# A transformer block on eight cores: the largest weight found by TensorE and VectorE, low halves of h by VectorE, biases loaded elsewhere, new orders

### Which function is being tuned?

```python
def fp4_quant_dequant(x):                      # blocks of 16 along the last dim
    scale = max(abs(block)) / 6.0              # at least 1e-12
    q = GRID[searchsorted(MID, abs(block / scale))] * sign(block) * scale
def fp4_linear(x, w):
    return einsum('bsk,nk->bsn', fp4_quant_dequant(x), fp4_quant_dequant(w))

x = x + attention(layernorm(x), ctx_1024, ctx_1024, w_q, b_q, w_k, b_k, w_v, b_v, w_o, b_o)
n = layernorm(x)
h = silu(fp4_linear(n, w_gate)) * fp4_linear(n, w_up)      # 512 -> 1408
x = x + fp4_linear(h, w_down)                              # 1408 -> 512
```

### What does the change do?

The maximum of a group over the 128 partitions no longer comes from GpSimd's all-reduce. TensorE transposes the column (or two) of per-partition maxima into a tp bank, VectorE reduces the row to one number per column, and TensorE multiplies it, broadcast over 128 columns, with a small identity, which puts it on every partition; VectorE reads it there. That takes three more fills of the tp banks. VectorE, not GpSimd, subtracts the low halves of h. The two broadcast bias loads go from ScalarE's queue to SyncE's, b_v ahead of w_v and b_o behind unit 6. The orders on all five queues are new, those of the squares, halves and fills too.

```diff
-        gmax_done, gmax_shared = sem("gmax_done"), sem("gmax_shared")
+        gmax_done, gmax_top, gmax_shared = sem("gmax_done"), sem("gmax_top"), sem("gmax_shared")
...
             sp.dma_start(wq, wqT).then_inc(ld_wq, 16)
+            sp.dma_start(bv, b_v.partition_broadcast(CTX)).then_inc(ld_bv, 16)
             sp.dma_start(wv, wvT).then_inc(ld_wv, 16)
...
             for u in range(0, 7):
                 load_unit(u)
+            sp.dma_start(bo[:, :], b_o.partition_broadcast(P)).then_inc(ld_bo, 16)
             sp.dma_start(wo[:, :, :], woT).then_inc(ld_wo, 16)
...
-            def share_max(k):
-                pool.wait_ge(gmax_done, k + 1)
-                columns = 1 if k == DOWN else 2
-                nc.gpsimd.partition_all_reduce(wmax_all[:, k, 0:columns], wmax[:, k, 0:columns], P,
-                                               bass.bass_isa.ReduceOp.max).then_inc(gmax_shared, 1)
...
-            def h_low(n):
-                low_half(pool, nc.gpsimd, "h", n)
...
             x_root(0)
             x_root(1)
-            add_bias(0)
-            add_bias(1)
-            add_bias(2)
-            add_bias(3)
             w_over_scale(0)
             w_over_scale(1)
-            share_max(0)
             w_over_scale(2)
+            add_bias(0)
             w_times_scale(0)
             w_over_scale(3)
+            w_low(0)
+            add_bias(1)
             w_times_scale(1)
-            w_low(0)
+            add_bias(2)
+            w_low(1)
             w_over_scale(4)
-            w_low(1)
+            w_times_scale(2)
+            add_bias(3)
             w_over_scale(5)
-            w_times_scale(2)
             w_low(2)
             w_times_scale(3)
-            share_max(1)
             w_low(3)
             w_over_scale(6)
...
+            def turn_largest(k):
+                name, columns = ("m", k), 1 if k == DOWN else 2
+                pe.wait_ge(gmax_done, k + 1)
+                next_bank(name)
+                nc.tensor.transpose(bank_of(name)[0:columns, 0:P], wmax[:, k, 0:columns], ident[:, :]) \
+                    .then_inc(turned, 1)
+
+            def spread_largest(k):
+                name, columns = ("m", k), 1 if k == DOWN else 2
+                pe.wait_ge(gmax_top, k + 1)
+                nc.tensor.matmul(bank_of(name)[:, P:P + columns], wtop[0:columns, k:k + 1].to_broadcast([columns, P]),
+                                 ident[0:columns, 0:columns], start=True, stop=True).then_inc(gmax_shared, 1)
...
             spread_v()
             queries(0)
+            turn_largest(0)
             queries(1)
+            spread_largest(0)
             queries(2)
             queries(3)
...
-            def load_broadcasts():
-                act.dma_start(bv, b_v.partition_broadcast(CTX)).then_inc(ld_bv, 16)
-                act.dma_start(bo[:, :], b_o.partition_broadcast(P)).then_inc(ld_bo, 16)
...
             x_layernorm(0)
-            load_broadcasts()
             x_layernorm(1)
+            x_layernorm(2)
             copy_x(0)
-            x_layernorm(2)
             x_layernorm(3)
             copy_x(1)
             copy_x(2)
             copy_x(3)
             w_squares(0)
             copy_values()
+            copy_queries(0)
             w_squares(1)
-            copy_queries(0)
             copy_queries(1)
+            copy_queries(2)
             w_high(0)
-            copy_queries(2)
+            copy_queries(3)
             w_squares(2)
             w_high(1)
-            copy_queries(3)
+            exps(0)
             w_squares(3)
-            exps(0)
-            w_high(2)
-            w_squares(4)
             copy_probs(0, 0, 0)
             copy_probs(0, 0, 1)
             copy_probs(0, 1, 0)
+            w_high(2)
             copy_probs(0, 1, 1)
+            exps(1)
+            w_squares(4)
             w_high(3)
-            exps(1)
-            w_squares(5)
+            copy_att(0)
             copy_probs(1, 0, 0)
             copy_probs(1, 0, 1)
+            exps(2)
             copy_probs(1, 1, 0)
-            exps(2)
+            copy_probs(1, 1, 1)
+            copy_probs(2, 0, 0)
+            exps(3)
+            copy_probs(2, 0, 1)
+            copy_probs(2, 1, 0)
+            w_squares(5)
+            copy_probs(2, 1, 1)
+            copy_att(1)
...
+            def top_weights(k):
+                name, columns = ("m", k), 1 if k == DOWN else 2
+                wait_turned(dve, name)
+                nc.vector.tensor_reduce(wtop[0:columns, k:k + 1], bank_of(name)[0:columns, 0:P], AX.X, ALU.max) \
+                    .then_inc(gmax_top, 1)
+
             def weight_scales(k):
 
                 columns = 1 if k == DOWN else 2
                 top, inv, up, up6, floor = [t[:, k, 0:columns] for t in (wmax_all, winv, wsc, wsc6, wfloor)]
-                step = 7 * k
+                step = 6 * k
+                name = ("m", k)
                 dve.wait_ge(gmax_shared, k + 1)
-                nc.vector.tensor_scalar(top, top, 2.0 ** -60, 2.0 ** 100, ALU.max, ALU.min).then_inc(scale_step, 1)
-                dve.wait_ge(scale_step, step + 1)
+                nc.vector.tensor_scalar(top, bank_of(name)[:, P:P + columns], 2.0 ** -60, 2.0 ** 100, ALU.max, ALU.min) \
+                    .then_inc(free[FILL[name][0]], 1)
+                wait_copied(dve, name)
                 nc.vector.tensor_scalar(top.bitcast(I32), top.bitcast(I32), EXP_BITS, None, ALU.bitwise_and) \
                     .then_inc(scale_step, 1)
+                dve.wait_ge(scale_step, step + 1)
+                nc.vector.tensor_scalar(inv, top, 1.0 / W_TOP, None, ALU.mult).then_inc(scale_step, 1)
                 dve.wait_ge(scale_step, step + 2)
-                nc.vector.tensor_scalar(inv, top, 1.0 / W_TOP, None, ALU.mult).then_inc(scale_step, 1)
-                dve.wait_ge(scale_step, step + 3)
                 nc.vector.reciprocal(up, inv).then_inc(scale_step, 1)
                 if k == DOWN:
                     dve.wait_ge(h_step, 4)
                     nc.vector.tensor_tensor(out_inv[:, :], inv, h_inv[:, :], ALU.mult).then_inc(scale_step, 1)
                 else:
                     nc.vector.tensor_scalar(gu_inv[:, k, :], inv, 1.0 / UP, None, ALU.mult).then_inc(scale_step, 1)
-                dve.wait_ge(scale_step, step + 5)
+                dve.wait_ge(scale_step, step + 4)
                 nc.vector.tensor_scalar(up6, up, -SIXTH, None, ALU.mult).then_inc(scale_step, 1)
                 nc.vector.tensor_scalar(floor, up, -FLOOR, None, ALU.mult).then_inc(scale_step, 1)
-                dve.wait_ge(scale_step, step + 7)
+                dve.wait_ge(scale_step, step + 6)
...
+            def h_low(n):
+                low_half(dve, nc.vector, "h", n)
...
             add_key_bias()
             w_maxima(0)
             w_divide(0)
-            w_maxima(1)
             w_inverse(0)
             add_value_bias()
+            w_maxima(1)
             w_maxima(2)
             w_divide(1)
+            w_round(0)
             w_maxima(3)
             w_inverse(1)
-            w_round(0)
+            w_maxima(4)
             largest_weights(0)
+            w_maxima(5)
+            top_weights(0)
+            w_maxima(6)
             w_rounded(0)
             w_divide(2)
-            w_maxima(4)
+            w_divide(3)
             w_inverse(2)
-            w_divide(3)
-            w_maxima(5)
+            w_divide(4)
             weight_scales(0)
...
```

More of the change, by code:

```diff
@@ L427, in _ @@
             load_unit(12)
+            y_turn(0)
             w_turn(8)
@@ L440, in _ @@
             w_turn(13)
+            w_turn(14)
+            w_turn(15)
             h_turn(0)
-            w_turn(14)
+            w_turn(16)
             h_turn(1)
-            w_turn(15)
             h_turn(2)
             h_turn(3)
-            w_turn(16)
             h_turn(4)
@@ L543, in _ @@
             w_over_scale(7)
+            y_root(0)
             w_over_scale(8)
             w_over_scale(9)
-            y_root(0)
             w_times_scale(4)
+            w_over_scale(10)
+            w_low(4)
             w_times_scale(5)
             y_over_scale(0)
-            w_low(4)
-            w_over_scale(10)
+            w_low(5)
+            w_times_scale(6)
             y_root(1)
[L553 to L556, removed]
             w_times_scale(7)
             w_low(6)
-            y_over_scale(1)
+            y_times_scale(0)
             w_low(7)
             y_root(2)
+            y_over_scale(1)
+            y_low(0)
             w_times_scale(8)
-            w_times_scale(9)
             w_low(8)
             y_times_scale(1)
-            w_times_scale(10)
+            y_root(3)
             y_over_scale(2)
             y_low(1)
-            y_root(3)
+            w_times_scale(9)
+            w_over_scale(11)
+            y_over_scale(3)
             w_low(9)
+            w_over_scale(12)
             y_times_scale(2)
+            w_over_scale(13)
+            y_low(2)
+            w_times_scale(10)
```

(299 more changed lines are left out.)

147 lines of the change are left out of this document (38 added, 109 removed), and 36 rows, old and new, of tables (FILL_ORDER, HALF_ORDER, SQUARE_ORDER).

### What does the profiler show before the change?

How to read it: one execution, slowest core, us unless ns; L and a number is a source line. 1 busy time by engine, 2 the same in 40 slices (tenths; PEclk the granted TensorE clock), 3 DMA queues, 4 the chain that set the end, 5 groups by cost and what they waited for, 6 DMA issues and landing times.

```text
span 262.6 us, 2398 instructions; the slowest of 8 cores (255.6 to 262.6 us)
## 1 busy us (share of the span) xinstructions
PE 191.0 (73%) x768; PEld 102.5 (39%) x768; DVE 163.9 (62%) x270; ACT 86.5 (33%) x125; POOL 156.1 (59%) x106
## 2 busy tenths in 40 slices
PE   7298997005387938996989559893856889957694
PEld 7192742003265614644644224341332334533231
DVE  2207860915899445788979656966289889274204
ACT  1400430034274132635554242530133633541100
POOL 6104710099660292679888867830697999898600
PEclk9955999755798668677599959999879999999979
DMA  5999992003440040004595789100046245655414
GB/s 151 319 280 330 262 306 121 1 0 68 92 80 2 0 81 0 1 8 93 99 229 123 167 168 235 25 17 0 0 79 115 48 81 105 118 99 111 90 38 160
DMA packets 54835, 28.25 MB, mean 108 GB/s; under 512 B 50779, under 2 KB 50907, under 8 KB 54312
## 3 DMA queue, kind: packets, MB, share of 16 engines
q1 hardware_dynamic: 54304, 27.69, 43.9%
q10 hardware_dynamic: 520, 0.42, 0.8%
HBM read 14.48 MB, written 1.05 MB: 59 GB/s over the span
## 4 chain that ended last, share of the span: by engine, by line
POOL 29%; DMA 20%; issue 17%; PE 13%; DVE 13%; ACT 4%; SPq 2%; DVEq 0%; ACTq 0%; POOLq 0%
POOL half L368 13%; DMA gu<-half 9%; POOL w_raw L173 8%; POOL w_raw L196 7%; DMA dnT<-in_wvT 7%; PE tp L717 4%; PE sc L742 3%; ACT half L364 3%; PE sc L662 2%; DVE w_amax L155 2%; PE sc L685 2%; DVE w_raw L184 2%; DMA dnT<-half 2%; DMA w_raw<-in_ffn_w 2%; DVE w_raw L190 1%
## 5 line engine op out<-in xcount | busy, mean ns | idle before, releaser
L730 PE MATMUL tp<-gu,xT 128*128 128x512 f16 (+1 forms) x288 | 64.6, 384 | 18.9 <-DVE w_raw L1240 17.9
L368 POOL TENSOR_TENSOR half<-w_raw,half 128x1024 f16<-128x1024 f32 (+1 forms) x23 | 46.9, 2041 | 16.6 <-ACT half L364 9.3
L730 PEld LDWEIGHTS tp<-gu,xT 128*128 128x128 f16 x288 | 29.0, 103 | 54.8 <-issue 28.4
L173 POOL TENSOR_TENSOR w_raw<-w_raw,w_rec 128x1024 f32<-128x1024 f32 (+1 forms) x17 | 31.8, 1876 | 21.8 <-DVE w_rec L168 14.8
L364 ACT ACTIVATE half<-w_raw 128x1024 f16<-128x1024 f32 (+1 forms) x23 | 23.3, 1017 | 58.5 <-POOL w_raw L196 35.9
L184 DVE SCALAR_TENSOR_TENSOR w_raw<-sq,w_raw 128x1024 f32<-128x1024 f32 (+1 forms) x23 | 26.7, 1162 | 19.9 <-ACT sq L179 19.9
L742 PE MATMUL sc<-dnT,gu 128*128 128x512 f16 x132 | 31.0, 395 | 8.6 <-DMA gu<-half 7.1
L179 ACT ACTIVATE sq<-w_raw 128x1024 f32<-128x1024 f32 (+1 forms) x23 | 22.7, 988 | 33.3 <-DVE w_raw L190 16.2
L196 POOL TENSOR_TENSOR w_raw<-w_raw,w_amax 128x1024 f32<-128x1024 f32 (+1 forms) x17 | 31.8, 1877 | 2.1 <-DVE w_amax L1151 2.1
L685 PE MATMUL sc<-kbd,qT 128*128 128x308 f32 x32 | 14.6, 624 | 21.6 <-ACT qT L872 17.5
L190 DVE SCALAR_TENSOR_TENSOR w_raw<-sq,w_raw 128x1024 f32<-128x1024 f32 (+1 forms) x23 | 26.8, 1164 | 0.2
(11 more groups left out here) (93 smaller groups left out, 243.4 us busy)
## 6 DMA issues: line engine op xcount, KB each, us to landing
w_raw<-in_ffn_w SPq DMA_DIRECT2D x16, 512.0 KB, 21.7
x_res<-in_x SPq DMA_DIRECT2D x2, 512.0 KB, 5.2
dnT<-in_wkT SPq DMA_DIRECT2D x1, 1024.0 KB, 10.0
gu<-in_wqT SPq DMA_DIRECT2D x1, 1024.0 KB, 12.7
dnT<-in_wvT SPq DMA_DIRECT2D x1, 1024.0 KB, 17.8
wo<-in_woT SPq DMA_DIRECT2D x1, 1024.0 KB, 28.4
out<-x_res SPq DMA_DIRECT2D x4, 256.0 KB, 2.1
gu<-half SPq DMA_TRANSPOSE x17, 4.3
```

The lines of the kernel that those rows point to most:

```text
L173: nc.gpsimd.tensor_tensor(blocks(u.values[n]), blocks(u.values[n]), per_block(u.rec[n]), ALU.mult) \
L368: engine.tensor_tensor(halves_of(kind, n, 1), whole_of(kind, n), halves_of(kind, n, 0), ALU.subtract) \
L730: last = nc.tensor.matmul(bank_of(name)[:, 0:width], yT[:, a, c, t * P:(t + 1) * P], gu[:, units_[0]:units_[-1] + 1, :, w, c * P:(c + 1) * P],
```

### How long did it take before?

| | |
|---|---|
| time, median of 3 runs | 266.48 us (265.94 to 267.61) |
| profiled execution, its own time | 264.46 us |
| its span on the slowest core | 262.6 us (cores: 255.6 to 262.6) |
| mean granted TensorE clock, die 0 and die 1 | 0.804 and 0.852 |
| TensorE busy | 191.0 us, 73% |
| VectorE busy | 163.9 us, 62% |
| ScalarE busy | 86.5 us, 33% |
| GpSimd busy | 156.1 us, 59% |
| GpSimd, low halves (23) | 46.9 us |
| GpSimd, all-reduce over partitions (3) | 1.1 us busy, 23.5 us idle just before them |
| VectorE, first rounding pass over 128x1024 f32, mean | 1.16 us |
| TensorE, first product of the scores starts | 61.87 us |
| chain that ended last | GpSimd 29%, DMA 20%, issue 17%, PE 13%, DVE 13% |

### What was predicted before the run?

GpSimd's in-order queue was taken as the bound where the change acts. Gains of 14 + 8 + 10 (gaps) + 3 (low halves) = 35 us, less 1 for detours, gave 34 and so 232 us, range 221 to 246.

### Did it help?

The edit saved 7.0% of the run time.

The changed kernel takes 248.37 us (248.04 to 252.88, 4 runs) against 266.58 us in the same comparison: ratio 0.9297, interval 0.9259 to 0.9336. It is faster by 7%, or 18 us; 34 were forecast, and the time lies 2.4 us above the range. In some executions the cores of one die show a lower granted clock and take longer, as in that of 252.88 us; ratios and intervals leave these executions out.

The account below looks back on a forecast made before the run.

Parts of the forecast that it names:

- The first gap: GpSimd idle 11.61 us ahead of the first all-reduce and 6.93 behind; without it the scores start about 14 us earlier.
- the second and third gap: GpSimd idle around the second (6.16, 7.32 us) and third all-reduce (5.71, 7.02); counted 8 of 14 and 10 of 13 us.
- the detours: Three detours of the maxima over TensorE and VectorE, replacing the all-reduces; counted as a cost of 1 us.
- the low halves: Six leave GpSimd in the tail, 11.7 us; VectorE pays 1.16 each, 6.4 in all; counted 3 us net gain.
- the new orders and moved biases: Changed queue orders and bias loads moved to another queue; counted as 0.
- the three gaps: GpSimd's idle time around its three all-reduces, 46 us in all; counted as gains of 14, 8 and 10 us.

### Why the direction was right and the size wrong

**The main cause is as forecast: the all-reduce over partitions held GpSimd's queue.** It shows 0.4 us busy but stood in gaps of 13 to 19 us, three times in the kernel before. With the all-reduce put back into the changed kernel the time rose from 248.4 to 277.1 us, 28.7 us; with the new maxima alone put into the kernel before it fell by 14.9 us, to 251.4. Both show it, in the new orders and in the old ones.

**The first gap: near the forecast in the changed kernel.** The forecast was that the scores start about 14 us earlier, since ScalarE's copy of the queries had stood behind a conversion that needed the first scale. On the slowest cores they start 15.9 us earlier (61.87 and 45.95), by the medians of the eight cores 14.0; with the new maxima alone 15.7 and 10.6. One reading under the forecast was wrong: part of the gaps was taken as waiting for the maxima. VectorE's last step to those of the first group ended at 33.0 us, before GpSimd went idle at 33.6, so none of the 11.61 us ahead of the first all-reduce was that, nor of the 6.16 and 5.71 us ahead of the others:

```profile
32.63 0.40 DVE L1123 TENSOR_REDUCE wmax<-w_amax 128x2 f32<-128x256 f32 x1
```

**The failed step: the second and third gap were added to the first as 8 and 10 us.** The forecast read the gaps in the old orders and counted 31 us for the three, after 1 us for the detours. In the old orders, replacing the all-reduces gave 14.9. The lead, how much earlier a step starts than in the kernel before, shows where: by the medians of the cores it is 10.6 us at the scores, and the second and third gap together added less than 5 to that, not 18. Freed GpSimd waits 10.52 us for VectorE's inverse of unit 6 where the second gap had been, and the lead is 9.7 us at the last maxima; behind the third gap it is 19.3, and 15.3 at the end. That shortfall of 16 us is as large as the whole miss of 16.4: the low halves gave 2 us more than counted, and the new orders and moved biases, counted as 0, are 2.4 us the other way, not clear of noise.

**The same miss, read in the new orders.** There the three gaps are worth 28.7 us, near the 31 counted. But the new orders, with the moved biases and low halves, cost 10.5 us while the gaps stand (277.1 against 266.6), where the forecast had 0 and 3 us of gain. What a gap is worth depends on the orders around it; the forecast read the gaps in the old orders and let the new ones cost nothing.

**Where the lead goes in the changed kernel.** By the medians of the cores it is 14.0 us at the scores, 26.9 when the attention of tile 0 is added and still 23.7 at GpSimd's low half of unit 7, but 13.1 at the maxima of the last unit. Removing the third gap brings it to 24.5, and 16.7 are left at the end. On the slowest cores GpSimd's low halves of units 7 and 10 show the first loss, in the kernel before

```profile
131.57 2.12 POOL L368 TENSOR_TENSOR half<-w_raw,half 128x1024 f16<-128x1024 f32 x1
152.94 2.12 POOL L368 TENSOR_TENSOR half<-w_raw,half 128x1024 f16<-128x1024 f32 x1 [0.75 <-ACT half L364]
```

and in the changed one, a lead of 25.5 us and then of 7.5:

```profile
106.10 2.12 POOL L369 TENSOR_TENSOR half<-w_raw,half 128x1024 f16<-128x1024 f32 x1
145.47 2.13 POOL L369 TENSOR_TENSOR half<-w_raw,half 128x1024 f16<-128x1024 f32 x1 [1.46 <-ACT half L365]
```

**What takes it in the tail: VectorE.** It is busy 19.76 of 20 us at 190 to 210 us, 17.21 before. Its busy time over the kernel rose by 20.4 us, of which 9.6 are the low halves of h, and at least 5.6 are longer waits inside the same 37 small operations on block maxima (21.5 us before, 27.1 now, 7.0 as operations that GpSimd does not hold). While GpSimd works on SBUF, such an operation of 0.2 or 0.3 us lasts up to 2.2. The forecast had VectorE pay 6.4 us for the moved halves, at the length of its rounding passes, and nothing else. Replacing the 37 operations by plain copies that are not held, which leaves out the factor, bound and gain of the block scales, took the changed kernel to 240.1 us, 7.6 us less, and the kernel before to 263.4, 3.2 us less. With the copies the lead over the kernel before hardly falls in the tail: 26.4 us behind the third gap, 25.0 at the end, against 24.5 and 16.7. So the change raised the price of these waits by about 4.4 us, give or take 2. That GpSimd's idle gaps had let these operations through, and had left VectorE slack to take the rest, fits this but is argued.

The Trainium skill, page "SBUF — State Buffer", section "Who interferes with whom", says that VectorE and GpSimd share a pair of SBUF ports as an exclusive lock, that `tensor_scalar` can take it through a mode that reads on both ports, that a `tensor_tensor` with both inputs in SBUF contends with GpSimd's reads, and that `tensor_reduce` on this chip never does. The trace agrees: `tensor_scalar` on 64 columns takes 0.2 or 0.3 us alone and 1.78 and 2.16 beside GpSimd, the low halves of h on VectorE 1.16 or up to 2.92, and `tensor_reduce` on the same 64 columns 0.21, at 172.5 us in the kernel with the copies, where GpSimd is busy throughout 170 to 190 us.

**The low halves of h: right direction, sized small.** Forecast 3 us net; put back on GpSimd they cost 5.1 us (medians 253.8 against 248.4). They cost VectorE 9.6 us in all against the 6.4 forecast: 1.79 us for each of the five full ones, not 1.16. (1.16 is the mean over passes of two sizes; the full ones take 1.21.) So the move paid in spite of a higher price than counted. GpSimd, which took 11.7 us for them, stands in the same cycle of steps for h, so that each half taken from its queue brings the next multiplication forward; that last reading is argued, not measured.

**What stays open.** What takes the lead between 105 and 155 us, from 24 us to 13, is not known. The small operations on block maxima are not it: with the copies the lead falls there too, from 22.9 to 15.1 us. Nor do the buffers for the f16 halves set the time: a third one removed 15.5 of 18.9 us of ScalarE's waits for transposes and moved the time by less than 3 us, if at all. ScalarE waits 29.5 us in the changed kernel for VectorE's second rounding pass, which frees the one buffer of squares, and 16.8 us in the kernel before; whether a second such buffer, or another order of the units and tiles here, would give the rest was not tried.

### What carries over to other kernels?

An operation whose busy time is small can hold an in-order queue for more than thirty times as long: read the gap on both sides of it. Gaps must not simply be added up; follow the freed engine to its next wait (here for VectorE, 10.52 us) and ask which engine is next to full, since the gain can end there. And a gap has no price of its own: the same three were worth 14.9 us in one set of orders and 28.7 in another. Where a table of leads rests on one core, look at the others. Before work is laid on VectorE beside a busy GpSimd, look at the spread of its small operations: where the same shape takes 0.2 and 2.2 us, busy time holds waiting, and another form of the operation may be free of it.

### What did the runs show of the hardware that was not expected?

GpSimd does nothing for 6.7 to 7.3 us after each `partition_all_reduce` and for at least 5.7 us ahead of it, in every kernel that has one: 6.93, 7.32 and 7.02 us behind it in the kernel before, 7.07, 6.71 and 6.75 where it was put back. It is no wait for data: in the kernel before the maxima were done at 33.0, 76.1 and 172.5 us and GpSimd was idle from 33.6, 76.6 and 173.2; in the two other kernels that have all-reduces they were done by 0.3 us after it went idle at the latest. The first of a kernel has the longest idle time ahead of it, 11.61, 12.15 and 10.50 us in the three. That is at least 13 us of the queue for 0.4 us of work; the profile does not show what fills them.

The length of VectorE's `tensor_scalar` on 128x64 f32 depended on what GpSimd did: 0.30 to 2.16 us in one kernel for the same line and shape. `reciprocal` at the same shape stayed at 0.54 us, and the full rounding passes, with one input in PSUM, at about 1.21 us throughout. In the changed kernel the line of the gain, six operations on the maxima of h (duration min, median and max in ns):

```profile
L163 DVE TENSOR_SCALAR h_amax<-h_amax,h_scales x6: 296/2098/2161, 167.9 to 225.2; 128x64 f32<-128x64 f32 x5, 128x32 f32<-128x32 f32 x1
```

and as copies through `tensor_reduce`:

```profile
L163 DVE TENSOR_REDUCE h_amax<-h_amax x6: 178/207/209, 168.0 to 217.4; 128x64 f32<-128x64 f32 x5, 128x32 f32<-128x32 f32 x1
```

GpSimd is held in turn. Its multiplication over 128x1024 takes 1.93 us, but beside a low half of h on VectorE 2.78 and 2.84, and that over 128x512 2.04 where it takes 1.05 otherwise. VectorE's low half came first here, and GpSimd ended 1.8 us, nearly a whole multiplication, behind it:

```profile
204.67 1.16 DVE L369 TENSOR_TENSOR half<-w_raw,half 128x1024 f16<-128x1024 f32 x1
204.83 2.78 POOL L173 TENSOR_TENSOR w_raw<-w_raw,h_rec 128x1024 f32<-128x1024 f32 x1 [1.07 <-DVE h_rec L168]
```
